# Attention by lags: the lag tiles of x come from a second layout in DRAM instead of TensorE transposes, and the repeated taps load in two transfers

### What does this kernel compute?

```python
# layer 0
x = x + _L0_conv_ref(_gn(x), qkv_w, qkv_dw_w, proj_w)
#   qkv = depthwise3x3(conv1x1(gn(x)))          288 channels
#   q, k normalised over all pixels; attn = softmax(q k^T / sqrt(16)), 6 heads of 16 channels
#   out = conv1x1(attn v)
# layer 1
x = x + _L1_conv_ref(_gn(x), w1, gamma, beta, running_mean, running_var, w2, b2, bias)
#   a 3x3 depthwise convolution whose taps come from the pooled channels through a small network
```

### Which lines change?

A second copy of x goes in as an input, `x_tiles` (68 x 128 x 1152 fp32): the same pixels, already with pixels on the partitions, halo and zero padding included. A tile row is now one load of 590 KB (393 KB for the four outer rows) straight into a ring of six raw rows. The transposes, their PSUM copies and the masks are gone. GpSimd's statistics loads begin when the sixth row has landed. The steps of the schedule are set anew: statistics every 2.6 blocks in place of 2, the fold from block 86 in place of 66, the v pairs from block 97 in place of 77. The depthwise taps, repeated over 97 partitions, load as 96 rows and then 1.

```diff
-XPAD = BANDS * W + 2 * HALO
-XROWS = 2
-XUNITS = TROWS // XROWS
+RAW_RING = 6
...
-TURN_AT = (0, 2, 4)
-LOW_AT = 6
+HIGH_AT = 2
+LOW_AT = 4
 TAIL_AT = 2
-STATS_STEP = 2
-EARLY = 66
-V_FIRST = 77
+STATS_STEP = 2.6
+EARLY = 86
+V_FIRST = 97
 COEF_STEP = 4
 V_STEP = (BLOCKS - 2 - V_FIRST) / (NU * UP)
...
 def rows_after(block):
 
-    return [row for row, g in turns_after(block) if g == len(turn_groups(row)) - 1]
...
+    row = block // PHASES + FIRST_ROWS
+    return [row] if block % PHASES == HIGH_AT and row < TROWS else []
...
-        raw = sb("x_turned_raw", [128, 2, LINE], stack=turned_stage)
-        xc = [sb(f"lag_x_{n}", [C, XROWS, XPAD], stack=turned_stage) for n in "ab"]
+        raw = sb("x_turned_raw", [128, RAW_RING, LINE], stack=turned_stage)
...
         @block.sync
         def _(sp):
-            def lag_load(n):
-
-                i = n % 2
-                if n >= 2:
-                    turns_through(sp, (n - 2) * XROWS + XROWS - 1)
-                y = n * XROWS - HALO
-                if n == XUNITS - 1:
-                    sp.wait_ge(last_band_zero, 1)
-                for b in range(BANDS):
-                    if 0 <= b * BH + y < H:
-                        sp.dma_start(xc[i][:, :, HALO + b * W:HALO + (b + 1) * W],
-                                     x[0, :, b * BH + y:b * BH + y + XROWS, :]).then_inc(xc_loaded[i], 16)
...
+            def row_load(row):
+
+                i = row % RAW_RING
+                if row >= RAW_RING:
+                    sp.wait_ge(hi_written, row - RAW_RING + 1)
+                    if is_inner(row - RAW_RING):
+                        sp.wait_ge(lo_written, inner_before(row - RAW_RING + 1))
+                a, b = (0, LINE) if is_inner(row) else (HALO * C, (HALO + PHASES) * C)
+                sp.dma_start(raw[:, i, a:b], x_tiles[row, :, a:b]).then_inc(raw_loaded[i], 16)
+
+            for row in range(RAW_RING):
+                row_load(row)
...
-            turns_through(pool, 3)
+            pool.wait_ge(raw_loaded[RAW_RING - 1], 16)
             for i in range(NU):
                 if i >= 4:
                     pool.wait_ge(stats_taken, (i - 3) * UP)
...
-            def turn(row, g):
...
-                for j in range(4):
-                    a = HALO + first + j
-                    ins = nc.tensor.transpose(turn_bank(row, g)[:, j * C:(j + 1) * C],
-                                              xc[n % 2][:, row % XROWS, a:a + 127 * PHASES + 1:PHASES],
-                                              ident_c)
-                ins.then_inc(tiles_turned, 1)
...
-                    dve.wait_ge(dw_loaded, 16)
+                    dve.wait_ge(dw_loaded, 32)
...
-            def raw_tiles(row, g):
...
-                for first, mask, turned in turned_parts(row, g):
-                    a = (first + HALO) * C
-                    ins = nc.scalar.activation(raw[:, row % 2, a:a + turned.shape[1]], turned, ACT.Identity,
-                                               scale=1.0 if mask is None else mask)
-                ins.then_inc(raw_written, 1)
-
             def high_half(row):
 
-                eng.wait_ge(raw_written, turn_index(row + 1, 0))
+                eng.wait_ge(raw_loaded[row % RAW_RING], (row // RAW_RING + 1) * 16)
...
-                    eng.dma_start(dw_all[:, :, :], dw_rep).then_inc(dw_loaded, 16)
+                    eng.dma_start(dw_all[0:C, :, :], dw_rep[0:C]).then_inc(dw_loaded, 16)
+                    eng.dma_start(dw_all[C:K1, :, :], dw_rep[C:K1]).then_inc(dw_loaded, 16)
...
+def x_tiles(image):
+
+    padded = np.pad(image, ((0, 0), (HALO, HALO), (HALO, HALO))).transpose(1, 2, 0)
+    rows = np.stack([padded[b * BH:b * BH + TROWS] for b in range(BANDS)], 1)
+    cols = [rows[:, :, j * PHASES:j * PHASES + RECORDS] for j in range(COLS_IN_TILE)]
+    return np.ascontiguousarray(np.stack(cols, 2)).reshape(TROWS, 128, LINE)
```

More of the change, by code:

```diff
@@ L77 @@
 FIRST_ROWS = 5
-FIRST_BANKS = 7
 BLOCKS = BH * PHASES
-TURN_AT = (0, 2, 4)
-LOW_AT = 6
+HIGH_AT = 2
+LOW_AT = 4
 TAIL_AT = 2
-STATS_STEP = 2
-EARLY = 66
-V_FIRST = 77
+STATS_STEP = 2.6
+EARLY = 86
+V_FIRST = 97
 COEF_STEP = 4
@@ L90, with inner_before @@
 LATE = NU - 1
[L93 to L101, removed]
 def is_inner(row):
     return HALO <= row < HALO + BH
+def inner_before(row):
+    return min(max(row - HALO, 0), BH)
 def rows_after(block):
-    return [row for row, g in turns_after(block) if g == len(turn_groups(row)) - 1]
[L114 to L119, removed]
+    row = block // PHASES + FIRST_ROWS
+    return [row] if block % PHASES == HIGH_AT and row < TROWS else []
 def lows_after(block):
@@ L202 @@
 _at = 0
-for _name, _n in (("ident", 128), ("inside", 2), ("avg_sum", C), ("spread", 128), ("group_of", NG), ("off_head", C),
+for _name, _n in (("ident", 128), ("avg_sum", C), ("spread", 128), ("group_of", NG), ("off_head", C),
                   ("counts", NL), ("ones", 1),
@@ L228, in constants @@
     part("ones")[:] = 1.0
-    part("inside")[:, 0] = p % COLS_IN_TILE > 0
-    part("inside")[:, 1] = p % COLS_IN_TILE < COLS_IN_TILE - 1
     for dy in range(3):
@@ L266, in at, with build @@
     return steps.index(name) + 1
-def build(nc, x, qkv_wT, dw_t, lag_t, dw_rep, dw_v, proj_wT, w1T, bn, w2T, b2, bias, const, out):
+def build(nc, x, x_tiles, qkv_wT, dw_t, lag_t, dw_rep, dw_v, proj_wT, w1T, bn, w2T, b2, bias, const, out):
     f32 = mybir.dt.float32
@@ L428, in build @@
         coef_stored, coef_loaded, dw_loaded = sem("coef_stored"), sem("coef_loaded"), sem("dw_loaded")
-        xc_loaded = [sem(f"xc_loaded_{n}") for n in "ab"]
-        last_band_zero = sem("last_band_zero")
+        raw_loaded = [sem(f"raw_loaded_{n}") for n in range(RAW_RING)]
         selections_loaded, w_2T_loaded = sem("selections_loaded"), sem("w_2T_loaded")
-        tiles_turned, raw_written = sem("tiles_turned"), sem("raw_written")
         hi_written, lo_written = sem("hi_written"), sem("lo_written")
@@ L459, in build @@
         SETUP_DMAS = 9
-        ZEROS = 12
+        ZEROS = 8
         block = ctx.enter_context(nc.Block())
@@ L468, in ring_bank @@
             return bank((T_BANK if j < RING_EARLY else 2) + j % 2)
[L470 to L483, removed]
         def store_group(eng, g, part):
@@ L497, in units_stored @@
                 eng.wait_ge(x1_stored[j], len(range(j, units, IN_RING)) * 16)
-        def turns_through(eng, row):
-            eng.wait_ge(tiles_turned, turn_index(row, len(turn_groups(row)) - 1) + 1)
         @block.sync
         def _(sp):
-            def lag_load(n):
-                i = n % 2
-                if n >= 2:
-                    turns_through(sp, (n - 2) * XROWS + XROWS - 1)
-                y = n * XROWS - HALO
-                if n == XUNITS - 1:
-                    sp.wait_ge(last_band_zero, 1)
-                for b in range(BANDS):
-                    if 0 <= b * BH + y < H:
-                        sp.dma_start(xc[i][:, :, HALO + b * W:HALO + (b + 1) * W],
-                                     x[0, :, b * BH + y:b * BH + y + XROWS, :]).then_inc(xc_loaded[i], 16)
-            b = CONSTS["inside"][1]
+            def row_load(row):
[8 more added lines that the diff above has]
+                row_load(row)
+            b = CONSTS["ident"][1]
             sp.dma_start(ct[:, 0:b], const[:, 0:b]).then_inc(ident_loaded, 16)
-            sp.wait_ge(setup_zeros, 4)
-            for n in range(3):
-                lag_load(n)
             for dst, src in ((ct[:, b:], const[:, b:LATE_CONST]), (w_qkvT[:, :], qkv_wT),
@@ L530, in _ @@
                 sp.dma_start(edge_rows[0:C, i, HALO:HALO + W], x[0, :, r, :]).then_inc(edge_rows_loaded, 16)
-            for n in range(3, XUNITS):
-                lag_load(n)
+            for row in range(RAW_RING, TROWS):
+                row_load(row)
             sp.wait_ge(coef_stored, 16)
@@ L607, in _ @@
             n = 0
-            for zeros in (xc[0][:, :, 0:HALO + W], xc[0][:, :, XPAD - HALO:], xc[1][:, :, 0:HALO],
-                          xc[1][:, :, XPAD - HALO:], edge_rows[:, :, :], edge_cols[:, :, :]):
+            for zeros in (edge_rows[:, :, :], edge_cols[:, :, :]):
                 nc.gpsimd.memset(zeros, 0.0).then_inc(setup_zeros, 1)
@@ L659, in _ @@
                 v_load(u)
[L660 to L664, removed]
                 v_store(u - 2)
@@ L777, in _ @@
             small = bank(V_BANK)
-            for row in range(FIRST_ROWS):
-                for g in range(len(turn_groups(row))):
-                    turn(row, g)
             for blk in range(BLOCKS):
                 lag_products(blk // PHASES, blk % PHASES)
-                for row, g in turns_after(blk):
-                    turn(row, g)
                 for d in coefs_after(blk):
@@ L802, in _ @@
                     v_pair(n)
-            pe.wait_ge(raw_written, turn_index(TROWS, 0))
             pe.wait_ge(v_kept, NU * UP)
@@ L1022, in low_half @@
                 dve.wait_ge(hi_written, row + 1)
```

(27 more changed lines are left out.)

### What does the profiler show before the change?

The page is one execution under the profiler, slowest core; times in us unless marked ns, Lnnn a source line. Parts: engine busy times, 40 slices in busy tenths (PEclk is TensorE's granted clock), DMA queues, the critical chain, the costliest instruction groups (busy, mean ns, idle before and its releaser), DMA issues.

```text
span 1496.7 us, 15086 instructions; the slowest of 8 cores (1466.2 to 1496.7 us)
## 1 busy us (share of the span) xinstructions
PE 1324.7 (89%) x5691; PEld 996.3 (67%) x5691; DVE 1041.3 (70%) x895; ACT 699.6 (47%) x1271; POOL 141.2 (9%) x268
## 2 busy tenths in 40 slices
PE   6699629999999999999999999998776667898896
PEld 5588517878878878878787788774222344566674
DVE  5477325889898898988989889786454333453496
ACT  4255305565556556566555655411000232455874
POOL 2011010000000000000000000000111111222121
PEclk9799859999999999999999999998877979899998
DMA  9799401432424323333342323196999999999786
GB/s 203 175 248 266 101 15 53 114 99 83 114 64 127 86 83 95 96 106 100 91 106 85 106 64 101 45 256 153 302 309 317 307 265 281 282 228 240 223 239 174
DMA packets 84469, 239.42 MB, mean 160 GB/s; under 512 B 10403, under 2 KB 53196, under 8 KB 68836
## 3 DMA queue, kind: packets, MB, share of 16 engines
q1 hardware_dynamic: 61690, 122.13, 32.1%
q0 software_dynamic: 22480, 113.27, 26.5%
q10 hardware_dynamic: 228, 3.06, 0.6%
HBM read 159.62 MB, written 78.79 MB: 159 GB/s over the span
## 4 chain that ended last, share of the span: by engine, by line
PE 80%; DMA 12%; issue 4%; DVE 2%; SPq 1%; ACT 0%; POOL 0%; POOLq 0%; ACTq 0%; DVEq 0%
PE banks L758 43%; PE banks L978 14%; PE banks L774 7%; PE banks L933 5%; PE banks L743 5%; DMA dw_all<-in_dw_rep 3%; DMA lag_x_b<-in_x 2%; DMA v_in<-v 2%; DMA v_x<-v 2%; DMA x<-v_x 1%; DMA x<-x_in 1%; PE banks L834 1%; DMA v_sum_a<-in_x 1%; PE banks L724 1%; DMA lag_x_a<-in_x 1%
## 5 line engine op out<-in xcount | busy, mean ns | idle before, releaser
L758 PE MATMUL banks<-x_moving,x_turned 128*128 128x480 f32 x3072 | 791.4, 406 | 2.7 <-ACT x_turned L1333 2.7
L758 PEld LDWEIGHTS banks<-x_moving,x_turned 128*128 128x128 f32 x3072 | 576.2, 191 | 152.7 <-issue 64.9
L1036 DVE SCALAR_TENSOR_TENSOR v_sum_a<-v_rows_a,v_dw,v_sum_a 96x2048 f32<-96x2048 f32 (+1 forms) x136 | 304.2, 2237 | 38.5 <-ACT v_sum_a L1404 35.0
L1036 DVE SCALAR_TENSOR_TENSOR v_sum_b<-v_rows_b,v_dw,v_sum_b 96x2048 f32<-96x2048 f32 x128 | 300.4, 2347 | 36.3 <-ACT v_sum_b L1404 33.1
L1347 ACT ACTIVATE x_turned_raw<-banks 128x192 f32<-128x192 f32 (+1 forms) x187 | 71.2, 381 | 196.2 <-PE banks L743 196.2
L933 PE MATMUL banks<-v_in,out_w 96*96 96x512 f32 x216 | 116.7, 693 | 19.7 <-DMA v_in<-v 18.2
L774 PE MATMUL banks<-v_x,w_fold 96*96 96x512 f32 x256 | 131.8, 596 | 0.0
L1023 DVE TENSOR_TENSOR x_turned<-x_turned_raw,x_turned 128x1152 fp32r<-128x1152 f32 x64 | 86.5, 1352 | 62.3 <-ACT x_turned L1333 62.0
L1347 ACT ACTIVATE x_turned_raw<-banks,constants 128x192 f32<-128x192 f32 x122 | 50.7, 415 | 121.0 <-PE banks L743 120.6
L1208 DVE TENSOR_TENSOR x_in<-banks,x_in 96x1024 f32<-96x1024 f32 x54 | 64.8, 1217 | 51.4 <-PE banks L933 51.4
L933 PEld LDWEIGHTS banks<-v_in,out_w 96*96 96x96 f32 x216 | 39.2, 188 | 86.4 <-issue 55.5
(11 more groups left out here) (243 smaller groups left out, 1330.1 us busy)
## 6 DMA issues: line engine op xcount, KB each, us to landing
v_x<-in_x POOLq DMA_DIRECT2D x48, 768.0 KB, 8.6
x_in<-in_x SPq DMA_DIRECT2D x27, 768.0 KB, 17.7
v_in<-v SPq DMA_DIRECT2D x27, 768.0 KB, 20.8
x<-x_in POOLq DMA_DIRECT2D x27, 768.0 KB, 13.7
lag_x_a<-in_x SPq DMA_DIRECT2D x67, 192.0 KB, 3.9
lag_x_b<-in_x SPq DMA_DIRECT2D x67, 192.0 KB, 4.4
v<-v_sum_b POOLq DMA_DIRECT2D x16, 768.0 KB, 4.8
v<-v_sum_a POOLq DMA_DIRECT2D x15, 768.0 KB, 4.8
```

The costliest lines, as they stand in the source:

```text
L758: ins = nc.tensor.matmul(bank(k)[:, 0:LAGN], xt[:, slot, start:start + 128], xm[:, first:first + 5, p * C:(p + 1) * C], start=(r == 0 and ...
L1036: nc.vector.scalar_tensor_tensor(o, vb[u % 2][:, dy:dy + rows, dx:dx + W], v_dw[:, t:t + 1], o, ALU.mult, ALU.add).then_inc(v_tap, 1)
```

### How long did it take before?

| | us |
|---|---|
| median of three runs | 1490.16 (1483.93 to 1496.27) |
| span of the profiled execution, slowest core | 1496.7 |
| spans of the eight cores in it | 1466.2 to 1496.7 |
| first lag matmul starts | 22.5 |
| the v pairs start | 217 |
| the 512 blocks end | 971 |

### What was predicted before the run?

TensorE set the pace until about 970 us; after the change VectorE bounds the v stage. The lag stage ends near 856 us, not 970: 1490 - 114 = 1376, plus 4 for late taps, gives 1380 us, range 1354 to 1408.

### What happened to the run time?

Change in run time: -7.5%.

| | before | after |
|---|---|---|
| median, us | 1490.18 (1483.93 to 1496.27) | 1379.14 (1370.89 to 1421.58) |
| ratio | | 0.9247, 95% interval 0.9214 to 0.928 |
| span of the profiled slowest core, us | 1496.7 | 1375.8 |
| median over the eight cores: v pairs start | 213.2 | 192.2 |
| median over the eight cores: last lag matmul starts | 965.8 | 853.0 |

The changed kernel is faster by 111 us; its run of 1421.58 us had the cores of one die at a lower granted clock (0.88 to 0.91) and does not enter the ratio. The v pairs are the pairs of matmuls that make v, and the v stage is the time from the first v pair to the last lag matmul. The last lag matmul starts 113 us earlier on the median core: 21 us of that is there when the v pairs start, 92 us come in the stage of the v pairs (752.6 us before, 660.8 after).

The account below looks back on a forecast made before the run.

Parts of the forecast that it names:

- Transposes at 0.41 us a group: On TensorE: one group of four transposes costs 0.41 us end to end; 200 groups, 82 us, are removed.
- The load of 97 rows: Repeated taps, before the v pairs: one slow 97-row transfer at about 20 GB/s; 96 rows should land in some 6 us.
- The early wait: TensorE's 30.36 us wait for a row load, at 21 us, nearly goes, as six rows load ahead of the statistics.
- The statistics end near 163 us: Before the v pairs: statistics end near 163 us instead of 158, although TensorE is then 20 blocks further.
- the v pairs begin near 185: After the statistics, the fold and rectangles take about 20 us, so v pairs begin near 185 us instead of 217.
- 4 to 5 MB more: DMA engines before the statistics end: an estimated 4 to 5 MB more, as row loads grow from 26 to 39 MB.
- The v stage at about 670 us, bound by VectorE: From first v pair to last lag matmul: VectorE becomes the bound, about 670 us in place of 753; TensorE needs 660.
- VectorE's term: In the v stage: 248 taps and 52 low halves, 652 us; taps start only some 18 us after the first pair.
- The stage behind it: The 527 us behind the lag stage have no part in the change.
- 4 us for late taps: Behind the lag stage: 4 us added for VectorE's late taps running into the next stage.
- Row loads that come too late, and a low clock: Slower case: late row loads hold TensorE at its low idle clock, 0.67, ending near 1510 us; chance of slower 0.01.

### Why was the prediction right, and where its steps missed?

The main cause, outright: the kernel is 111 us faster because TensorE set its pace up to the end of the lag matmuls, and the change took TensorE's transposes away and the waits in front of the v pairs (the pairs of matmuls that make v; the v stage runs from the first of them to the last lag matmul). With 187 of the 200 groups of four transposes put back on TensorE, with no load or copy beside them, the kernel took 1439.5 us instead of 1379.1: 60 of the 111 us. With the repeated taps in one load of 97 rows it took 1409.8 us: 31 us. The rest, 20 us, no run isolated; the traces show where it can come from: the first lag matmul starts at 16.4 us on the median core instead of 23.4, and the wait of 30.36 us for a row load at 21 us of the kernel before is gone (TensorE was busy for only 17.3 us from 22 to 50 us), less what the DMA engines took back before the v pairs. How much of that the new steps of the schedule bring is open, as the run with the old steps had a low granted clock (0.82 to 0.84 on its slowest core); an estimate is some 13 us, from v pairs that start 13 us earlier with the old steps and 20 more blocks of 1.325 us behind that start.

On the path it adds up so. The v stage was 752.6 us on the median core and is 660.8. The run with the transposes put back had 725.7 us, so 65 us are transposes; the other 27 us fit the 20 blocks of six lag matmuls that now run before the v pairs (20 x 1.325 = 26.5 us). The v pairs start 21 us earlier in spite of those blocks. Point by point:

- **Transposes at 0.41 us a group, 82 us of TensorE in all: right in kind, and paid only in part.** Only the 150 groups behind the start of the v pairs showed in the time (65 us, 0.43 us each). The groups ahead of it cost nothing when put back: the v pairs started at 191.6 us with them and at 192.2 us without.
- **The load of 97 rows runs at about 20 GB/s for its own sake: right.** Alone put back it took 49.45 us again, with the DMA engines 0.06 busy, and moved the v pairs by 32 us. As 96 rows and 1 it was done within some 6 us, as forecast (issued at 171.6 us, its 1.01 MB moved by 178).
- **The early wait nearly goes: right.** TensorE was busy for 32.3 of the 34 us from 16 to 50 us, where it had been busy for 17.3 of the 28 us from 22 to 50 us.
- **The statistics end near 163 us, and the v pairs begin near 185: missed by 7 us on the median core and 12 us on the slowest, for the most part in the bytes of the DMA engines.** On the slowest core the statistics ended at 171.5 us and the v pairs began at 197.2; on the median core the v pairs began at 192.2. So 8 of the 12 us lie in the statistics and 4 in the steps between them and the v pairs, the fold of the group norm among them, which took 26 us where 22 were allowed. The prediction took 4 to 5 MB more. The slowest core moved 40.2 MB up to 171 us, against 34.3 MB up to 158 us before, so 5.9 MB more. The rate was near what the sum implies: 34.3 + 4.5 MB by 163 us is 238 GB/s, and 235 were measured. That this term is on the path was shown by statistics loads with half of the bytes: the v pairs began 22 us earlier and the kernel took 1355.5 us.
- **The v stage at about 670 us, bound by VectorE: missed by 9 us, and half wrong in kind.** It took 660.8 us. That is near the 660 us that the same prediction had worked out for TensorE's 415 blocks of lag matmuls and 128 v pairs, but TensorE alone needs 656 us, its gapless time in the stage with one tap left out; the other 5 us come from the two engines together. VectorE's term was too high: 652 us of work behind a start of 18 us. The first tap did come 18.1 us after the first pair, but VectorE was busy for only 638 us. Its 248 taps and 49 low halves (not 52) sum to 648 us by their durations, of which 10 us are counted twice where one begins before the last has ended. The two limits lie within 5 us of each other: with one tap of eight left out the stage took 656 us, and with one lag matmul of six left out it took 656 us too (with a granted clock of 0.87 to 0.95 on its cores).
- **The stage behind it has no part in the change, but 4 us for late taps: the first half holds within the scatter, the second missed.** The median of the eight profiled spans fell by 117 us and the start of the last lag matmul by 113. The slowest core has 518 us behind its last lag matmul where it had 526; from core to core of the changed kernel this ranges from 495 to 518 us. The late taps added nothing: VectorE's last tap ends 25 us behind the last lag matmul before and after.
- **Row loads that come too late, and a low clock: did not happen.** Waits of TensorE for ScalarE's rows came to 9.5 us in all before the v pairs, and the granted clock was 0.93 from 50 to 175 us and 1.00 in the v stage.

The misses point opposite ways: on the profiled slowest core the v pairs start 12 us late, the stage is 9 us short, the part behind it 9 us short (518 for 527), and the 4 us for late taps are not there. So the profiled span, by the prediction's terms 1386 us (185 + 670 + 527 + 4), was 1375.8. It fell by 121 us, the median of the runs by only 111, and that difference between one execution and the median made the 10 us good. That 1380 us met 1379.1 so closely is therefore luck in part: the sum was better than its terms.

### What carries over to other kernels?

An instruction taken from the busiest engine was worth its end to end cost only in the stage where that engine ended last (150 groups, 65 us); in the stretch that waited for the DMA engines it was worth nothing, so count such instructions by stage. When the removed work leaves two engines at nearly the same load, the chain of waits names only one of them (VectorE here, with 48% of the span), and only taking work from each in turn showed that neither alone is the next thing to shorten. Look at the row count of every transfer that is slow with the DMA engines idle: 97 rows took 49 us, and as 96 and 1 they were off the path.

### What did the runs show of the hardware that was not expected?

TensorE's granted clock can be well under 1.00 while TensorE has no gap at all: 0.82 to 0.84 on one core of the chip that ran the old steps of the schedule, in stretches of 100 us with PE busy 100.00, while the changed kernel had 1.00 in the same stage. It was not that chip alone: over the whole span the kernel before had 0.928 to 0.951 on cores 0 to 3 there in all seven runs, and the kernel with the old steps 0.891 to 0.925 on the same cores in all nine. What sets the difference was not tested. The kernel with five lag matmuls a block, on the same chip at 0.89 in the v stage, still had a stage of 656 us, on its core with the highest clock (0.95) as on the slowest (0.89): TensorE was busy for 621 of 657 us on the slowest and had time to spare.
